# A four-layer graph network: layer norm sums from accumulators, the relation turned through DRAM, the neighbour scores spread through DRAM

**Profiler page.** How to read it: one execution, slowest core, us unless ns; L and a number is a source line. 1 busy time by engine, 2 the same in 40 slices (tenths; PEclk the granted TensorE clock), 3 DMA queues, 4 the chain that set the end, 5 groups by cost and what they waited for, 6 DMA issues and landing times.

```text
span 1259.5 us, 29245 instructions
## 1 busy us (share of the span) xinstructions
PE 1204.4 (96%) x10043; PEld 1186.4 (94%) x10043; DVE 1103.2 (88%) x2589; ACT 878.4 (70%) x1997; POOL 449.0 (36%) x714
## 2 busy tenths in 40 slices
PE   5889999999999999999999999999999999999986
PEld 4779999999999999999999999999999999999985
DVE  6888899988989999998999999999998999987765
ACT  4667767776776777777676777777677777776654
POOL 1333334233344334334443433343433334332311
PEclk9999999999999999999999999999999999999998
DMA  4213442425443434535343453534444253443230
GB/s 150 51 35 52 84 77 51 84 52 102 79 91 58 91 58 85 92 66 100 57 83 60 92 92 57 93 59 88 70 92 84 50 100 58 80 88 51 51 68 27
DMA packets 528261, 93.03 MB, mean 74 GB/s; under 512 B 504400, under 2 KB 523344, under 8 KB 528208
## 3 DMA queue, kind: packets, MB, share of 16 engines
q1 hardware_dynamic: 528208, 92.33, 39.3%
HBM read 44.05 MB, written 39.85 MB: 67 GB/s over the span
## 4 chain that ended last, share of the span: by engine, by line
PE 70%; DVE 16%; ACT 6%; issue 4%; DMA 3%; SPq 1%; POOL 0%; ACTq 0%; DVEq 0%; POOLq 0%
PE relation L443 18%; PE gates L443 14%; PE aggregate L443 12%; PE attention L443 7%; PE gates L632 6%; PE aggregate L661 5%; PE aggregate L668 3%; PE gates L639 3%; PE aggregate L462 2%; DVE hT L1528 2%; DVE E L1371 2%; DVE E L1357 2%; DVE rhs_lo L1329 1%; DMA x_kept<-hv 1%; DVE hv L1523 1%
## 5 line engine op out<-in xcount | busy, mean ns | idle before, releaser
L443 PE MATMUL gates<-aT_hi,w_hi 128*128 128x256 f32 x768 | 218.8, 285 | 3.1 <-DVE aT_lo L1329 2.9
L443 PE MATMUL gates<-aT_lo,w_hi 128*128 128x256 f32 x768 | 214.6, 279 | 0.0
L443 PE MATMUL gates<-aT_hi,w_lo 128*128 128x256 f32 x768 | 214.3, 279 | 0.0
L1779 POOL TENSOR_TENSOR ln<-mv,minus_one 128x2 f32<-128x2 f32 x128 | 45.3, 354 | 340.5 <-DVE mv L1338 338.0
L443 PEld LDWEIGHTS gates<-aT_hi,w_hi 128*128 128x128 f32 x768 | 144.5, 188 | 4.4 <-issue 3.0
L443 PEld LDWEIGHTS gates<-aT_lo,w_hi 128*128 128x128 f32 x768 | 144.5, 188 | 0.0
L443 PEld LDWEIGHTS gates<-aT_hi,w_lo 128*128 128x128 f32 x768 | 144.3, 188 | 0.0
L1039 ACT ACTIVATE tr<-gates,br 128x256 f32<-128x256 f32 x192 | 80.3, 472 | 43.9 <-PE gates L443 43.9
L1055 ACT ACTIVATE hv<-aggregate,bh 128x256 f32<-128x256 f32 x192 | 80.5, 474 | 41.1 <-PE aggregate L668 40.7
L443 PE MATMUL aggregate<-aT_hi,w_hi 128*128 128x256 f32 x384 | 107.7, 280 | 0.0
L443 PE MATMUL aggregate<-aT_lo,w_hi 128*128 128x256 f32 x384 | 107.3, 279 | 0.0
(11 more groups left out here) (210 smaller groups left out, 4582.6 us busy)
## 6 DMA issues: line engine op xcount, KB each, us to landing
X<-in_x_dram SPq DMA_DIRECT2D x32, 256.0 KB, 2.9
XR<-XH SPq DMA_DIRECT2D x32, 256.0 KB, 3.1
out_dram<-YO SPq DMA_DIRECT2D x32, 256.0 KB, 3.4
p_kept<-E SPq DMA_DIRECT2D x30, 256.0 KB, 3.3
E<-p_kept SPq DMA_DIRECT2D x120, 64.0 KB, 2.4
x_kept<-SQ SPq DMA_DIRECT2D x30, 256.0 KB, 3.2
rel<-x_kept SPq DMA_DIRECT2D x120, 64.0 KB, 2.4
x_kept<-hv SPq DMA_DIRECT2D x30, 256.0 KB, 3.3
```

Source lines behind the costliest of these rows:

```text
L443: mm = pe.matmul(o, l, r, start=start and j == 0, stop=stop and j == len(terms) - 1, skip_group_check=True)
L1779: pool.tensor_tensor(small[:, 2, :], means[:, :, 0], minus_one[:, :], ALU.mult).then_inc(ready, 1)
```

**Timings so far.**

| what | value |
|---|---|
| time, median of 3 (lowest, highest) | 1264.27 us (1260.34, 1265.54) |
| time of the profiled execution | 1261.35 us |
| its span | 1259.5 us |
| TensorE busy | 1204.4 us, 96% |
| VectorE busy | 1103.2 us, 88% |
| ScalarE busy | 878.4 us, 70% |
| GpSimd busy | 449.0 us, 36% |
| granted TensorE clock, mean | 0.994 |
| DMA queue of the kernel, share of 16 engines | 39.3%, 92.33 MB |
| share of the chain that ended last: TensorE, VectorE, ScalarE, issue, DMA | 70%, 16%, 6%, 4%, 3% |

**Task.**

```python
def _layernorm(x, axis=-1, eps=1e-05):
    m = jnp.mean(x, axis=axis, keepdims=True)
    v = jnp.var(x, axis=axis, keepdims=True)
    return (x - m) / jnp.sqrt(v + eps)

# layer 0: graph attention
h = x @ W;  s1 = h @ a1;  s2 = h @ a2
e = leaky_relu(s1[:, :, None] + s2[:, None, :], 0.2) * adj
x = _layernorm(x + elu(softmax(e, axis=2) @ h + beta * h))
# layer 1: relation
rel = adj.T * (q @ k.T)
rel = rel / norm(rel, axis=2)
x = _layernorm(x + rel @ v)
# layer 2: graph convolution
x = _layernorm(x + norm_adj @ (x @ weight) + bias)
# layer 3: three gated steps on h = x, then
x = _layernorm(x + h)
```

**Modification.** It has three parts, and the order of the steps in every engine's list is a new one.

1. Layer norm. `bn_stats` and `bn_aggr` on VectorE are gone. The residual step on VectorE writes each half with `accum_out`, which gives the sum of a row. GpSimd makes minus the mean of it (`center`), ScalarE runs a pass of `Square` with that bias and `accum_out`, which gives the variance, and GpSimd goes on as before. This is done for all four layers of all graphs.
2. Relation. From turn 1 on VectorE turns `rel` in 32x32 blocks (`rel_blocks`), SyncE writes them to DRAM (one transfer) and reads them back regrouped (four transfers), and ScalarE squares them from SBUF. TensorE's four transposes go, and `l1_out` no longer waits for the squares.
3. Scores. From turn 1 on SyncE writes the column s2 to DRAM and reads it back spread to all partitions (`s2_row`). TensorE's two transposes go.

```diff
+            def s2_out(g, b):
+                sp.wait_ge(f[b]["s_ready"], 4 * g + 4)
+                sp.dma_start(s2_kept[b].rearrange("o (k p) -> p (o k)", p=P), s12[b][:, :, 1],
+                             allow_slow_non_contiguous=True).then_inc(f[b]["x_loaded"], 16)
+
+            def s2_spread(g, b):
+                sp.wait_ge(f[b]["x_loaded"], 48 * g)
+                sp.dma_start(s2_row[b][:, :], s2_kept[b].broadcast_to([P, N])).then_inc(f[b]["x_loaded"], 16)
...
+            def rel_out(g, b):
+
+                sp.wait_ge(f[b]["rel_masked"], 2 * g + 1)
+                spread(rel_kept[b], SQ[b], f[b]["rel_moved"])
+
+            def rel_regroup(g, b):
+
+                sp.wait_ge(f[b]["rel_moved"], MOVES * (g - 1) + SPREAD)
+                fetch(SQ[b], rel_kept[b], f[b]["rel_moved"])
...
             def l1_out(g, b):
                 s = f[b]
-                pe.wait_ge(s["norm_ready"], 2 * g + 2)
+                first(pe, g, s["norm_ready"], 2)
...
+            def square_sums(o, src, small, sums, which, ready):
+
+                for k in range(NT):
+                    last = act.activation(o[:, k, :], src[:, k, :], ACT.Square, bias=small[:, 2, k:k + 1],
+                                          scale=SQUARE_SHARE[which],
+                                          accum_out=sums[:, k, 1:2])
+                last.then_inc(ready, 1)
...
             def l1_norm(g, b):
                 s = f[b]
-                act.wait_ge(s["front_psum"], in_bank(g, "relT"))
+                if isinstance(g, int) and g == 0:
+                    act.wait_ge(s["front_psum"], in_bank(g, "relT"))
+                    turned = pF[b][:, :].rearrange("p (i n) -> p i n", i=NT)
+                else:
+                    act.wait_ge(s["rel_moved"], MOVES * g)
+                    turned = SQ[b]
                 for i in range(NT):
-                    act.activation(SQ[b][:, i, :], pF[b][:, i * N:i * N + N], ACT.Square,
+                    act.activation(SQ[b][:, i, :], turned[:, i, :], ACT.Square,
                                    accum_out=rn[b][:, i:i + 1]).then_inc(s["norm_ready"], 1)
...
-            def statistics(rows_of, count, sums, means, n, done):
-                for k in range(count):
-                    dve.bn_stats(sums[:, k, :], rows_of[:, k, :]).then_inc(done, 1)
-                dve.wait_ge(done, 2 * count * n + count)
-                dve.memset(scratch[:, 0:1], 0.0)
-                for k in range(count):
-                    dve.bn_aggr(means[:, k, :], sums[:, k, :]).then_inc(done, 1)
...
+            def rel_blocks(g, b):
+                s = f[b]
+                dve.wait_ge(s["rel_masked"], 2 * g)
+                dve.wait_ge(s["part_hi"], parted(g, "xT1"))
+                dve.transpose(blocks_by_target(SQ[b]), blocks(rel[b])).then_inc(s["rel_masked"], 1)
...
                 for k in range(NT):
                     last = dve.scalar_tensor_tensor(Y[b][:, k, :], pF[b][:, k * D:k * D + D],
-                                                    rn[b][:, NT + k:NT + k + 1], X1[b][:, k, :], ALU.mult, ALU.add)
+                                                    rn[b][:, NT + k:NT + k + 1], X1[b][:, k, :], ALU.mult, ALU.add,
+                                                    accum_out=mv[b][:, k, 0:1])
...
-            def shift_and_scale(small, means, e, factor, ready, done):
-
-                pool.tensor_tensor(small[:, 2, :], means[:, :, 0], minus_one[:, :], ALU.mult).then_inc(ready, 1)
-                pool.tensor_scalar(small[:, 0, :], means[:, :, 1], e, factor, ALU.add, ALU.mult).then_inc(ready, 1)
+            def minus_mean(small, sums, which, ready):
+
+                pool.tensor_tensor(small[:, 2:4, :], sums[:, :, 0].unsqueeze(1).broadcast_to([P, 2, NT]),
+                                   parts[:, which, :, :], ALU.mult).then_inc(ready, 1)
+
+            def shift_and_scale(small, sums, which, ready, done):
+
+                pool.tensor_tensor(small[:, 0, :], sums[:, :, 1], eps[:, which, :], ALU.add).then_inc(ready, 1)
                 pool.wait_ge(ready, done + 2)
                 pool.tensor_tensor(small[:, 1, :], small[:, 0, :], minus_half[:, :], ALU.pow).then_inc(ready, 1)
                 pool.wait_ge(ready, done + 3)
-                pool.tensor_tensor(small[:, 3, :], small[:, 2, :], small[:, 1, :], ALU.mult).then_inc(ready, 1)
+                pool.tensor_tensor(small[:, 3, :], small[:, 3, :], small[:, 1, :], ALU.mult).then_inc(ready, 1)
```

More of the change, by code:

```diff
@@ L81, in four_layer_gnn_kernel @@
         minus_half = sb("minus_half", [P, NT])
-        minus_one = sb("minus_one", [P, NT])
+        parts = sb("parts", [P, 2, 2, NT])
+        eps = sb("eps", [P, 3, NT])
         slope = sb("slope", [P, NT])
-        scratch = sb("scratch", [P, 1])
         flags = sb("flags", [P, 1])
@@ L165, in four_layer_gnn_kernel @@
         w4_sum, w34_sum, w5_sum = hT[0][:, :, :], hT[1][:, :, :], XH[1][:, :, :]
+        s2_kept = [nc.dram_tensor(f"s2_kept{b}", [1, N], F32).ap() for b in range(BG)]
         def kept_in_dram(what):
             return [nc.dram_tensor(f"{what}_kept{b}", [16, 32 * P], F32).ap() for b in range(BG)]
-        x3_kept, h_kept, x1_kept, p_kept = [kept_in_dram(what) for what in ("x3", "h", "x1", "p")]
+        x3_kept, h_kept, x1_kept, p_kept, rel_kept = [kept_in_dram(what) for what in ("x3", "h", "x1", "p", "rel")]
         c = sems("loaded_first", "loaded_adj", "loaded_second", "loaded_third", "ident_zero", "ident_ready", "const_ready",
@@ L200, in in_gate, with x_there @@
             return 2 * (3 * g + t) + dict(r=1, z=2)[what]
+        def x_there(g):
+            return 16 if isinstance(g, int) and g == 0 else 48 * g - 16
         def in_first(g, what):
@@ L204, in in_first @@
                 return FIRST_BANK.index(what) + 1
-            return (len(FIRST_BANK) - 1) * g + (FIRST_BANK.index(what) + 1 if what != "s2" else 2)
+            return 2 * g + FIRST_BANK.index(what) + 1
         def first_part(g, what):
@@ L210, in in_bank @@
         def in_bank(g, what):
-            return (len(BANK) - 1) * g + BANK.index(what) + 1
+            if isinstance(g, int) and g == 0:
+                return BANK.index(what) + 1
+            kept = [x for x in BANK if x not in ("xT1", "relT")]
+            return len(kept) * g + 2 + kept.index(what) + 1
         def parted(g, what):
@@ L235, in four_layer_gnn_kernel @@
         FIRST, ADJ, SECOND, THIRD = 3, 2, 3, 13
+        SQUARE_SHARE = (D ** -0.5, 0.5 * D ** -0.5)
+        LAYER_EPS = (EPS, 0.25 * EPS, 4 * EPS)
+        CONSTANTS = 2 + 2 * len(SQUARE_SHARE) + len(LAYER_EPS)
         Q = P // 32
@@ L956, in normalise, with squares, squares3 @@
                                    scale=small[:, 1, k:k + 1]).then_inc(ready, 1)
+            def square_sums(o, src, small, sums, which, ready):
[4 more added lines that the diff above has]
+                last.then_inc(ready, 1)
+            def squares(g, b, layer):
+                s = f[b]
+                if layer == 0:
+                    act.wait_ge(s["rstd0"], 4 * g + 1)
+                    once(act, s["y_ready"], 2 * g - 1)
+                    square_sums(X1[b], Y0[b], ln0[b], mv0[b], 0, s["mean0"])
+                elif layer == 1:
+                    act.wait_ge(s["rstd_ready"], 8 * g + 1)
+                    square_sums(X2[b], Y[b], ln[b], mv[b], 0, s["mean_ready"])
+                else:
+                    act.wait_ge(s["rstd_ready"], 8 * g + 5)
+                    square_sums(XB[b], Y[b], ln[b], mv[b], 1, s["mean_ready"])
+            def squares3(g, b):
+                act.wait_ge(h[b]["rstd3"], 4 * g + 1)
+                square_sums(XR[b], YO[b], ln3[b], mv3[b], 0, h[b]["mean3"])
             def norm0(g, b):
@@ L992, in l1_rel_hi @@
                 s = f[b]
-                act.wait_ge(s["rel_masked"], g + 1)
+                act.wait_ge(s["rel_masked"], 1 if isinstance(g, int) and g == 0 else 2 * g)
                 copy(flat(yT[b][0]), flat(rel[b])).then_inc(s["rel_hi"], 1)
@@ new lines, in first_turns @@
+                l0_exp(0, 0); l0_exp(0, 1); l0_scale(0, 0); l0_scale(0, 1); matrix_hi("wv"); l0_p_hi(0, 0)
+                l0_p_hi(0, 1); l0_u_hi(0, 0); l0_u_hi(0, 1); l0_negative(0, 0); l0_elu_exp(0, 0); l0_negative(0, 1)
+                l0_elu_exp(0, 1); matrix_hi("u3"); squares(0, 0, 0); norm0(0, 0); matrix_hi("w4"); x1T_hi(0, 0)
+                squares(0, 1, 0); norm0(0, 1); l1_y_hi(0, 0); x0_hi(1, 0); x1T_hi(0, 1); l0_w02(1, 0); l1_v_hi(0, 0)
+                l0_w02(1, 1); l1_y_hi(0, 1); l0_exp(1, 0); l0_scale(1, 0); matrix_hi("w34"); l0_exp(1, 1)
@@ new lines, in first_turns @@
+                l1_v_hi(0, 1); l1_rel_hi(0, 0); l1_norm(0, 0); l0_scale(1, 1); l1_rel_hi(0, 1); l1_norm(0, 1)
+                w2_hi(); x0_hi(1, 1); squares(0, 0, 1); matrix_hi("w5"); l0_p_hi(1, 0); norm1(0, 0); l2_x_hi(0, 0)
+                l0_u_hi(1, 0); squares(0, 1, 1); l2_u_hi(0, 0); l0_p_hi(1, 1); l0_negative(1, 0); norm1(0, 1)
```

(123 more changed lines are left out.)

837 lines of the change are left out of this document (397 added, 440 removed).

**Estimate beforehand.** TensorE was taken to bound the kernel, busy 296.68 of 300 us in the steady stretch. Taking 20 us off it and giving back 5 us for waits and written-out turns came to 1249 us, with 8 chances in 10 for 1238 to 1266 us.

**After the run.** The edit cost 13.2% of the run time.

The changed kernel takes 1430.96 us in the median of four runs (1424.38 to 1436.26), the kernel before 1264.9 us on the same chip. The ratio is 1.132, with a 95% interval of 1.129 to 1.135: slower by 166 us.

What follows compares the result with a forecast made beforehand.

Steps and rivals of the forecast that it cites:

- the trips through DRAM delay only the relation's norm and the scores, which the interleaving can cover: Relation and scores through DRAM: delays hidden by interleaving, no time charged; about a quarter added to the DMA load.
- The second half of that step: Trips through DRAM: only the relation's norm and the scores were to be delayed; no size given.
- What the forecast took off TensorE: TensorE's chain: four relation transposes, 0.44 us, and two score transposes, 0.22 us, go for 30 of 32 graphs: 20 us.
- Nothing is added to TensorE: TensorE's list: the change removes transposes and adds no work there, so zero us added.
- The terms for VectorE and ScalarE: Busy times: VectorE relieved by about 80 us, 91% to about 86%; ScalarE gains 148 us, 73% to about 86%.
- 5 us given back: Of the 20 us saved, 5 us returned for ScalarE's possible hold-ups of TensorE and the written-out first and last turns.
- The rival named in the forecast: ScalarE at 86% delivers high parts late, 1.5 us at 16 turns over the saving: about 1270 us; no separate chance.

**Why the prediction was wrong.**

The forecast was 1249 us, from 1264 us, with a range of 1238 to 1266 us; 1431 us were measured. The main cause of the slowdown is the write of the neighbour scores to DRAM. It goes as 256 pieces of 4 bytes side by side in 1 KB, and 7 to 11 us pass from its issue until the spread behind it can be issued. With this write alone left out from turn 2 on the kernel took 1300.6 us, 130 us of the 166 us less, although the spread was still made. With all writes made but their pieces 512 bytes apart it took 1299.7 us, and with the scores spread by TensorE again 1303.9 us. The way to the other engines goes by ScalarE: it stood 88.8 us for the spread scores and 47.9 us for four reads of the attention that stand right behind the write in the queue and landed late with it. With the write left out these waits were 7.9 and 0.5 us.

**The step that failed was "the trips through DRAM delay only the relation's norm and the scores, which the interleaving can cover".** It put the scores' trip at nothing and had no landing time in it at all. In the kernel before the transfers of 64 to 256 KB that are made in every turn land after 2.4 to 4.5 us in the median, and the forecast gave no reason why one of 1 KB in small pieces should be no slower. The trace of the kernel before held a warning, its five bias loads, 1 KB each in pieces of 4 bytes (KB each, median us to landing):

```profile
braw<-in_L_gnn_w_b_dram SPq DMA_DIRECT2D x3, 1.0 KB, 5.0
braw<-in_L_gnn_u_b_dram SPq DMA_DIRECT2D x2, 1.0 KB, 5.3
```

They stood in a queue of start-up loads, so that number was no measurement of the pieces, but they were the one transfer of the same shape. The Trainium skill, page "DMA: Bandwidth & Descriptors", section "Rules for kernel authors", says that a transfer whose last dimension is not contiguous is cut into one descriptor per element. The traces agree: the packet records of the changed kernel hold 23921 packets of 4 bytes and those of the kernel without 28 of the 30 writes 16305, which is 272 for each write, its 256 elements and 16 more. The section "Specifications" of that page of the Trainium skill says that under 512 B the DMA engine does a read-modify-write. No run here shows that operation itself, and smallness alone did not decide: the same pieces of 4 bytes, written 512 bytes apart, landed after 1.9 us instead of 8.2 us.

**The second half of that step was that only the users of the moved data wait.** Each engine works through a fixed list, so a late transfer stops whatever stands behind its user. While ScalarE stood for the scores and for the late attention, 136.7 us together, the high parts behind them, which TensorE needs, came late too. That is how TensorE, which does not touch the scores any more, went from 2502 to 2215 matmuls in 300 us of the steady stretch; with the scores on TensorE again it ran 2428. SyncE stood 188.9 us for the write as well, but in the loop its list was not the path: behind the spread it waited another 10 to 12 us for the turned x3, with at most one copy to issue before that wait. How much its list cost in the first turns was not told apart.

**What the forecast took off TensorE did go, but it was not where the time was.** The forecast took 20 us off TensorE for the transposes that go (0.44 us and 0.22 us for 30 graphs). But the kernel with the scores spread by TensorE and the kernels without that work, the slow write left out or made fast, took nearly the same, 1303.9 and 1299 to 1301 us, with 75.7 and 75.5 to 75.7 us for a turn. So the two transposes of the scores, forecast at 6.6 us, were worth at most 3 to 5 us, hardly more than the noise, beside the spread that takes their place. With the scores on TensorE again it holds 60% of the chain that ended last, 70% before, so it sets the turn less than it did. The four transposes of the relation did not show as a gain: the kernel without them is 42 us slower. "Nothing is added to TensorE" was not so either: the written-out start of the changed kernel has 150 matmuls whose results are not used (`hold_clock`), against 50 before. They don't explain the loss, since with the scores on TensorE again the first gate came at 84.9 us, and at 84.6 us in the kernel before.

**The terms for VectorE and ScalarE held roughly.** VectorE was forecast 80 us less busy and is 69 us less. ScalarE was forecast 148 us more busy and is 133 us more. Squares with their accumulator reads follow each other every 0.50 us (at 677.16 and 677.66 us, for one pair), where 0.58 us had been taken: a square is longer, 500 ns instead of 382 ns, but its read overlaps the squares on both sides.

**The "5 us given back" for waits were far too few even without the scores' trip.** With the scores on TensorE again and the other two parts kept the kernel is 42 us slower than before, where the forecast for these two, the layer norm and the relation through DRAM, would have been a gain of 13 us (30 x 0.44 us) less those 5. By the starts of the first gate in the two profiles, 40 us between the spans are made up of 23.5 us in the first four turns, 11 us in eight turns of the loop (75.7 against 74.3 us each) and 5 us in the three turns after. In the loop, part of it is the order of SyncE's list: three issues stand between the turned x3 and the reads that fetch it, one of 2.41 us. From the write of x3 to these reads 4.7 us pass for one of the two graphs of a turn, where it was 3.3 us before. With the copy moved behind the reads it was 4.0 us, and the kernel took 1297.5 us and 75.3 us for a turn. Whether the rest comes from ScalarE's squares, the longer layer norm chain, the relation's trip or the rewritten order of the first turns was not told apart; the loss in the first turns was only measured, not explained.

**The rival named in the forecast**, ScalarE late at 86% busy with 1270 us, is not what happened: ScalarE was 76% busy in the steady stretch because it waited. With the scores spread by TensorE it was 83% busy there, and in that kernel, at 1303.9 us, a share of ScalarE in the 42 us is not ruled out.

**What to carry to other kernels.**

Before work is moved from an engine to a transfer, ask for its landing time in its own shape: how many pieces, how large, and how close they fall in DRAM. A transfer of 1 KB in 4-byte pieces was slower here than one of 256 KB, and writing the same two values per partition side by side, in pieces of 8 bytes, was enough to hide it. Ask also which transfers stand right behind it in the queue, as they can land late with it. Where every engine has a fixed list, a wait is charged to all that stands behind it, and the longest wait in a table need not be the one that costs: look at what comes next on that queue. And a saving on the busiest engine counts only while that engine still sets the turn: compare the turn, not the busy share.

**What the runs showed of the hardware.**

- The landing of a 1 KB write depended on where its pieces fell: 8.2 us for 256 pieces of 4 bytes side by side, 1.9 us for the same pieces 512 bytes apart, 3.9 us for 128 pieces of 8 bytes side by side, 3.7 us for these begun 32 bytes later. The 8.2 us are of the two writes of turn 1; for all 30 writes of the changed kernel the trace has only the time to the issue of the spread, 8.8 us in the median.
- Other transfers suffered with it. Reads of 64 KB issued right behind one such write landed after 9.3 to 9.8 us, where their median was 2.4 us in the kernel before. In the packet records 721 packets of 128 bytes took over 500 ns each in the changed kernel, 30 with pieces of 8 bytes, none with the pieces apart, none without the write; the median is 13 ns in the changed kernel.
- Why neighbouring pieces are slow was not settled. Both the number of pieces and their size were changed with the 8-byte form, so the runs don't say which of the two counts.
- The spread, 128 reads of the same 1 KB, took 3.3 us to land without the write, and removing it together with the write, for TensorE's transposes, gained nothing more.
- The issue of one copy within SBUF held SyncE for 2.41 us in one place of its list, where most issues took 0.4 to 0.6 us. Moved behind the reads it took 0.47 us. What makes an issue long was not tried.
